# Scattering layer 2's last rows into layer 3's order as they are normed, and loading the flags behind the first rows

**Profiler page.** The page is one execution under the profiler, slowest core; times in us unless marked ns, Lnnn a source line. Parts: engine busy times, 40 slices in busy tenths (PEclk is TensorE's granted clock), DMA queues, the critical chain, the costliest instruction groups (busy, mean ns, idle before and its releaser), DMA issues. The chain is left out here.

```text
span 3595.9 us, 37761 instructions
## 1 busy us (share of the span) xinstructions
PE 2877.3 (80%) x11517; PEld 1949.3 (54%) x11517; DVE 2057.0 (57%) x4836; ACT 988.0 (27%) x1795; POOL 2006.0 (56%) x2034
## 2 busy tenths in 40 slices
PE   5584899999999969969395728988978999999321
PEld 3363565655666537646384417876554565656211
DVE  8785666666676524588536954653552530355355
ACT  0051222232222213345231113323333333222221
POOL 0774677777777645556761663243757621042586
PEclk9896999999999989978575559999998999999655
DMA  4000111111111112223551347564648655253443
GB/s 152 5 14 19 24 35 35 35 33 31 34 32 31 30 46 58 70 57 85 144 127 32 104 112 206 160 180 137 166 120 241 189 173 126 63 142 100 128 122 87
DMA packets 316061, 331.27 MB, mean 92 GB/s; under 512 B 110092, under 2 KB 264755, under 8 KB 315273
## 3 DMA queue, kind: packets, MB, share of 16 engines
q1 hardware_dynamic: 124727, 132.25, 13.9%
q0 software_dynamic: 117120, 115.20, 13.5%
q10 hardware_dynamic: 74060, 81.94, 7.6%
HBM read 198.48 MB, written 124.58 MB: 90 GB/s over the span
## 5 line engine op out<-in xcount | busy, mean ns | idle before, releaser
L55 PE MATMUL l_ring<-l_owT,k_W 128*128 128x500 f32 x640 | 279.7, 596 | 11.1 <-DVE l_owT L2293 11.1
L318 PE MATMUL dense_ring<-dense_g,k_W 128*128 128x500 f32 x640 | 271.5, 582 | 0.0
L2279 DVE TENSOR_TENSOR_SCAN l_agg<-l_seg,l_carry,l_ring 128x500 f32<-128x500 bf16 x140 | 167.0, 1240 | 146.6 <-PE l_ring L2120 137.4
L2120 PE MATMUL l_ring<-k_ident,l_ms 125*128 125x125 f32 x560 | 83.6, 303 | 169.7 <-DVE l_ms L2266 168.8
L55 PEld LDWEIGHTS l_ring<-l_owT,k_W 128*128 128x128 f32 x640 | 123.0, 195 | 154.4 <-issue 141.7
L384 ACT ACTIVATE dense_g<-dense_ring,k_b 128x500 f32<-128x500 f32 x160 | 108.3, 677 | 344.8 <-PE dense_ring L318 344.4
L318 PEld LDWEIGHTS dense_ring<-dense_g,k_W 128*128 128x128 f32 x640 | 121.6, 190 | 139.0 <-issue 138.0
L2203 ACT ACTIVATE l_owT<-l_ring 128x500 f32<-128x500 f32 x180 | 94.7, 584 | 349.8 <-PE l_ring L2108 343.1
L2108 PE MATMUL l_ring<-k_ident,l_ow 125*128 125x125 f32 x880 | 117.1, 281 | 90.6 <-DMA l_ow<-X2s 64.2
L2120 PEld LDWEIGHTS l_ring<-k_ident,l_ms 125*128 125x128 f32 x560 | 73.0, 158 | 186.2 <-DVE l_ms L2266 176.0
L127 POOL TENSOR_SCALAR l_n_vare<-l_n_mv 125x4 f32<-125x4 f32 x40 | 15.2, 379 | 278.1 <-issue 240.9
(11 more groups left out here) (457 smaller groups left out, 7432.5 us busy)
## 6 DMA issues: line engine op xcount, KB each, us to landing
X<-l_y ACTq DMA_DIRECT2D x40, 448.0 KB
H<-l_y ACTq DMA_DIRECT2D x40, 448.0 KB
l_ow<-H SPq DMA_DIRECT2D x40, 448.0 KB
G<-l_y ACTq DMA_DIRECT2D x20, 896.0 KB
l_ow<-G SPq DMA_DIRECT2D x20, 896.0 KB
l_own<-X SPq DMA_DIRECT2D x20, 448.0 KB
l_ow<-X2s SPq DMA_DIRECT2D x20, 448.0 KB
l_res<-X2s SPq DMA_DIRECT2D x20, 448.0 KB
```

The source lines that it names most:

```text
L55: mm = e.matmul(out, w[:, k, m * P:(m + 1) * P], xT[:, k, :], start=first and k == 0, stop=last and k == blocks - 1)
L318: mm = e.matmul(ring[:, slot[n], 0:C], wt[:, k, m * P:(m + 1) * P], xin[:, k, :], start=k == 0, stop=k == nb - 1)
L2120: mm = e.transpose(bank((n, "m", b))[:, j * R:(j + 1) * R], rows(ms[q % 3], n)[:, j, b * P:(b + 1) * P], K["ident"][0:R, 0:R])
L2279: e.tensor_tensor_scan(a[:, b, :], sg[:, c * C:(c + 1) * C], bank((n, "m", b))[:, 0:C], carry[:, b:b + 1], ALU.mult, ALU.add).then_inc(s_e ...
```

**Old kernel.**

- median of 3 runs: 3599.09 us (3592.17 to 3602.8)
- the profiled execution's own time: 3597.61 us
- its span: 3595.9 us
- PE / PEld busy: 2877.3 us (80%) / 1949.3 us (54%)
- DVE / ACT / POOL busy: 2057.0 us (57%) / 988.0 us (27%) / 2006.0 us (56%)
- mean granted clock of TensorE: 0.87
- DMA: 331.27 MB, 92 GB/s over the span
- sparse part of layers 0 and 1: from 1336.7 us
- layers 2 and 3 (`layers23`): from 2142.7 us; layer 3's first transpose at 2699.07 us

**Task.**

```python
def _L2_gnn_ref(x, W_in, b_in, W_agg, W_self, b_hid, W_out, b_out, edge_index):
    h = x @ W_in + b_in
    deg = jnp.maximum(segment_sum(ones, dst), 1.0)[:, None]
    for l in range(3):
        agg = segment_sum(h[src], dst) / deg
        h = relu(agg @ W_agg[l] + h @ W_self[l] + b_hid[l])
    return h @ W_out + b_out

def _L3_gnn_ref(x, edge_index, W1, b1, W2, b2, W3, b3):
    # loops added to the edges; norm_edge = dinv[src] * dinv[dst]
    for W, b in ((W1, b1), (W2, b2), (W3, b3)):
        h = relu(segment_sum((h @ W)[src] * norm_edge[:, None], dst) + b)
    return h

x = _layernorm(x + _L0_gnn_ref(...))
x = _layernorm(x + _L1_gnn_ref(...))
x = _layernorm(x + _L2_gnn_ref(...))
x = _layernorm(x + _L3_gnn_ref(...))
```

**Modification.** In `layers01` the broad flag load (`seg`, 128 partitions x 5,001 bf16) is issued after the small flag tables and after the first messages are transposed. In `layers23` the two flag loads and the two biases are issued after the loads of the first three tiles. A normed tile of layer 2's last hop is scattered by GpSimd into X3s, in layer 3's order, instead of being stored to X3 by ScalarE's queue. Layer 3's first hop loads its own rows from X3s by two plain DMAs, and gathers its messages from X3s too; X3, the gathers of own rows and the store from them to X3s are gone. Self-scaled rows are scaled in place.

```diff
@@ layers01, sync
-            e.dma_start(seg[:], S["seg16"][0:1, :].broadcast_to([P, E + 1])).then_inc(s_seg, 16)
             for i in range(2):
...
             e.dma_start(bvR[:], A["L0_gnn_bv"].unsqueeze(0).broadcast_to([R, D])).then_inc(s_bv, 16)
+            e.wait_ge(s_Tm, 1)
+            e.dma_start(seg[:], S["seg16"][0:1, :].broadcast_to([P, E + 1])).then_inc(s_seg, 16)
@@ layers23, sync
-            for i in range(2):
-                e.dma_start(seg[i][:, 0:K["E"] + 1], ...).then_inc(s_seg, 16)
-            e.dma_start(bias1[:], ...).then_inc(s_bias, 16)
-            e.dma_start(biasG[:], ...).then_inc(s_bias, 16)
             for k in range(-3, END + 3):
+                if k == 0:
+                    for i in range(2):
+                        e.dma_start(seg[i][:, 0:K["E"] + 1], ...).then_inc(s_seg, 16)
+                    e.dma_start(bias1[:], ...).then_inc(s_bias, 16)
+                    e.dma_start(biasG[:], ...).then_inc(s_bias, 16)
                 n = k + 3
-                if there(n) and not gathered(n):
...
+                if there(n):
+                    if there(k) and turned(k):
+                        e.wait_ge(s_To, nturned[k])
+                    elif there(k):
+                        e.wait_ge(s_own, nlast[k])
+                    if kind(n) == (3, 0):
+                        hop_stored(e, n)
...
                     move(e, rows(ow[n % 3], n), rows_of(src, row(n)), s_line[n % 3])
                 n = k + 1
-                if there(n) and gathered(n):
-                    e.wait_ge(s_fetch[n % 3], fetched[n])
-                    move(e, rows_of(S["X3s"], row(n)), rows(ow[n % 3], n), s_swap[n % 3])
@@ layers23, gpsimd
                 n = k + 3
-                if there(n) and gathered(n):
...
-                    hop_stored(e, n)
-                    fetch(S["X3"], K["ownB" if steps[n][2] else "ownA"], ...)
...
-                                (3, 0): (S["X3"], "m2s"), (3, 1): (S["G"], "m1s"), (3, 2): (S["Z"], "m1s")}[kind(n)]
+                                (3, 0): (S["X3s"], "m1s"), (3, 1): (S["G"], "m1s"), (3, 2): (S["Z"], "m1s")}[kind(n)]
...
                 if there(k) and kind(k) == (3, 2):
                     root(k)
+                n = k - 2
+                if there(n) and kind(n) == (2, 2):
+                    i = n % 2
+                    e.tensor_copy(io[i][:], K["ownB" if steps[n][2] else "ownA"][:, steps[n][3] * J:(steps[n][3] + 1) * J])\
+                        .then_inc(s_io[i], 1)
+                    e.wait_ge(s_io[i], stored3[n] // (16 * J))
+                    e.wait_ge(s_x3, ntail[n])
+                    for j in range(J):
+                        e.indirect_dma_start(S["X3s"], bass.IndirectOffsetOnAxis(ap=io[i][:, j:j + 1], axis=0),
+                                             t[i][:, j, :], None).then_inc(s_st3[i], 16)
@@ layers23, scalar
                 if there(k - 2) and kind(k - 2) == (2, 2):
                     normed(k - 2).then_inc(s_x3, 1)
-                    e.wait_ge(s_x3, ntail[k - 2])
-                    move(e, rows_of(S["X3"], row(k - 2)), t[k % 2], s_st3[k % 2])
@@ layers23, vector
-            e.wait_ge(s_seg, 32)
-            e.wait_ge(s_bias, 32)
...
+                if q == 0:
+                    e.wait_ge(s_seg, 32)
+                    e.wait_ge(s_bias, 32)
```

More of the change, by code:

```diff
@@ L1608, in sums @@
                     e.memset(carry[:], 0.0)
+                    e.wait_ge(s_seg, 16)
                 if n >= 2:
@@ L1701, in _ @@
             e.wait_ge(s_bv, 16)
-            e.wait_ge(s_seg, 16)
             for k in range(-1, END + 2):
@@ L1812, in blocks @@
         return 4 if kind(k) == (3, 1) else 2
-    def gathered(k):
-        return kind(k) == (3, 0)
     def scaled(k):
@@ L1853, in on_slot @@
         return table
-    lined = on_slot(lambda k: not gathered(k), 3, 32)
-    fetched = on_slot(gathered, 3, 16 * J)
-    swapped = on_slot(gathered, 3, 32)
+    lined = on_slot(lambda k: True, 3, 32)
     resid = on_slot(lambda k: kind(k) in ((2, 2), (3, 2)), 2, 32)
     stored = on_slot(lambda k: kind(k) not in ((2, 2), (3, 2)), 2, 32)
-    stored3 = on_slot(lambda k: kind(k) == (2, 2), 2, 32)
+    stored3 = on_slot(lambda k: kind(k) == (2, 2), 2, 16 * J)
     norms = on_slot(lambda k: kind(k) in ((2, 2), (3, 2)), 2, 1)
@@ L1870, in normed_kind @@
         return kind(k) in ((2, 2), (3, 2))
-    def in_t(k):
-        return kind(k) == (2, 2) or (scaled(k) and gathered(k))
     def end_slot(k):
@@ L1928, in layers23 @@
         s_seg, s_bias = sem("s_seg"), sem("s_bias")
-        s_line, s_fetch, s_ms, s_swap, s_ix, s_io = ([sem(f"{n}{i}") for i in range(3)] for n in (
-            "s_line", "s_fetch", "s_ms", "s_swap", "s_ix", "s_io"))
+        s_line, s_ms, s_ix, s_io = ([sem(f"{n}{i}") for i in range(3)] for n in ("s_line", "s_ms", "s_ix", "s_io"))
         s_res, s_st, s_st3 = ([sem(f"{n}{i}") for i in range(2)] for n in ("s_res", "s_st", "s_st3"))
@@ L1991, in own_there @@
         def own_there(e, k):
[L1992 to L1995, removed]
+            e.wait_ge(s_line[k % 3], lined[k])
         @block.sync
         def _(e):
-            for i in range(2):
-                e.dma_start(seg[i][:, 0:K["E"] + 1], S["seg16"][i:i + 1, :].broadcast_to([P, K["E"] + 1])).then_inc(s_seg, 16)
-            e.dma_start(bias1[:], A["L2_gnn_b_hid"][1].unsqueeze(0).broadcast_to([R, D])).then_inc(s_bias, 16)
@@ L2002, in _ @@
-            e.dma_start(biasG[:], A["L3_gnn_b1"].unsqueeze(0).broadcast_to([R, 2 * D])).then_inc(s_bias, 16)
             for k in range(-3, END + 3):
-                n = k + 3
-                if there(n) and not gathered(n):
[L2006 to L2015, removed]
+                if k == 0:
+                    for i in range(2):
+                        e.dma_start(seg[i][:, 0:K["E"] + 1], S["seg16"][i:i + 1, :].broadcast_to([P, K["E"] + 1])).then_inc(s_seg, 16)
+                    e.dma_start(bias1[:], A["L2_gnn_b_hid"][1].unsqueeze(0).broadcast_to([R, D])).then_inc(s_bias, 16)
+                    e.dma_start(biasG[:], A["L3_gnn_b1"].unsqueeze(0).broadcast_to([R, 2 * D])).then_inc(s_bias, 16)
@@ L2016, in _ @@
+                n = k + 3
+                if there(n):
[5 more added lines that the diff above has]
+                        hop_stored(e, n)
+                    elif kind(n) != (2, 0):
                         e.wait_ge(s_st[hop_ago(n) % 2], stored[hop_ago(n)])
-                    src = {(2, 0): S["X2s"], (2, 1): S["H"][1], (2, 2): S["H"][2], (3, 1): S["G"], (3, 2): S["Z"]}[kind(n)]
+                    src = {(2, 0): S["X2s"], (3, 0): S["X3s"], (2, 1): S["H"][1], (2, 2): S["H"][2], (3, 1): S["G"], (3, 2): S["Z"]}[kind(n)]
@@ L2028, in _ @@
                         e.wait_ge(s_t, nlast[c])
-                    if kind(n) == (3, 2):
-                        c = hop_ago(hop_ago(n))
-                        e.wait_ge(s_swap[c % 3], swapped[c])
                     move(e, res[n % 2], rows_of(S["X2s"] if kind(n) == (2, 2) else S["X3s"], row(n)), s_res[n % 2])
@@ L2054, in _ @@
                 n = k + 3
-                if there(n) and gathered(n):
[L2056 to L2062, removed]
-                    hop_stored(e, n)
-                    fetch(S["X3"], K["ownB" if steps[n][2] else "ownA"],
-                          steps[n][3], io[n % 3], rows(ow[n % 3], n), s_io[n % 3], fetched[n] // (16 * J),
-                          s_fetch[n % 3])
                 if there(n) and msg(n):
@@ L2103, in turn_own @@
                     own_there(e, n)
-                src = t[n % 2] if scaled(n) and gathered(n) else rows(ow[n % 3], n)
+                src = rows(ow[n % 3], n)
                 for b in range(blocks(n)):
@@ L2208, in _ @@
                     own_there(e, n)
[L2209 to L2217, removed]
+                    out = rows(ow[n % 3], n)
                     for j in range(J):
@@ L2338, in _ @@
                     elif end_slot(k) < 2:
-                        e.wait_ge(s_To, nturned[max(c for c in range(END) if there(c) and in_t(c))])
+                        e.wait_ge(s_st3[end_slot(k)], max(stored3[c] for c in stored3 if c % 2 == end_slot(k)))
                     if msg(k):
@@ L2382, in build @@
         EA=scratch("EA", [E, 64]),
-        X1=scratch("X1", [2 * E, D]), X2=scratch("X2", [2 * E, D]), X3=scratch("X3", [2 * E, D]),
+        X1=scratch("X1", [2 * E, D]), X2=scratch("X2", [2 * E, D]),
         X2s=scratch("X2s", [2 * E, D]), X3s=scratch("X3s", [2 * E, D]),
```

**Predicted.** GpSimd was to replace TensorE as the limit in layer 2's last rows. 3599 + 62 (scatters) - 10 (layer 3's head) - 10 (layer 2's head) - 4 (layer 0's head) = 3637 us, range 3605 to 3662.

**Effect.** The kernel now needs 1.7% more time.

The kernel after took 3659.28 us (median of 4 runs, 3650.89 to 3671.15), beside 3600.95 us for the kernel before in the same series: a ratio of 1.0168, interval 1.0149 to 1.0188, some 60 us slower. The profiled execution has a span of 3658.4 us (before 3595.9 us).

What follows compares the result with a forecast made beforehand.

Steps and rivals of the forecast that it cites:

- GpSimd would become the limit, at about 17.8 us a tile: Layer 2's last ten rows with gathers: scatters add 6.1 us a row to GpSimd, against TensorE's 12; about 6 us lost each.
- Until layer 3's first transpose the loss would be 62 us: Layer 2's last pass: sixteen rows' scatters (98 us) against some 35 us of GpSimd idleness before, with waits 62 us lost.
- The flags would gain 14 us: Later flag loads: 10 us gained at layer 2's head, about 4 us at layer 0's head.
- the fourth tile's wait behind the flags: Layer 2's head: first rows land some 15 us earlier, but row four then waits behind the flags, leaving 10 us gain.
- Layer 3 would give back 10 us: Layer 3's head: messages come early; the 6.2 us stall before 2783 and about 4 us at the first two rows go.
- Nothing more later in layer 3: Layer 3 after its head: bound by TensorE, so no further gain.
- The strongest way to the other side: Layer 2's last pass loses only some 15 us as message ring and waits absorb scatters; 24 us gains leave 3590; faster 0.06.

**Why the prediction was right in its direction and its main mechanism, and short by 22 us.**

The main cause: one tile's four indirect scatters into layer 3's order need about 6 us of GpSimd's own time, and the change put them into the last pass of layer 2, where a tile took some 12 us and GpSimd had work for about 11.5 of them. GpSimd became the limit. With the normed tiles stored plainly by ScalarE's queue, and all else as in the kernel after, the kernel took 3571.84 us where the changed one took 3659.28 and the kernel before 3600.95: the scatters cost some 88 us, and everything else in the change gained some 28 us.

- **GpSimd would become the limit, at about 17.8 us a tile.** Right. The trace shows 17.1 to 19.2 us a tile over the ten tiles whose messages are still being gathered, 54.6 us more than before in all (60 predicted), and GpSimd waiting for nobody. With an addition of 2.36 us a tile left out of GpSimd's work, which has nothing to do with the scatters, the changed kernel took 3639.73 us, some 20 us less; over the ten tiles the traces differ by 16.8 us.
- **Until layer 3's first transpose the loss would be 62 us.** This step failed, by size. From TensorE's transpose of layer 2's sixth tile to that of layer 3's first the traces lose 7.7 + 83.2 = 91 us. The sum was the scatters' issue time (98 us) less GpSimd's idleness before (35 us); the waits, named beside it, added nothing. With 60 us for the ten tiles it left 2 us for everything else. The term that was mis-sized is the tail, the four tiles after the last gather: it cost 21.9 us more than before. GpSimd had some 11 us a tile to do there (9.3 us a tile was the pace before), but the tail ran at 14.5 to 15.3 us. With two buffers, a tile's sum waits until the scatter of the tile before last has landed; only then can its norm start, and behind that norm stands the next scatter. With four buffers, and all else as in the changed kernel, the four tiles took 42.9 us instead of 59.1. So about 16 of the 21.9 us were the wait for the landing, and about 6 us GpSimd's added work.
- **Smaller parts of the same step.** The ten tiles and the tail make 76.5 us. At the border of the layers 4.1 us more are lost: a gather of own rows is replaced by a plain load, but the last two tiles' scatters stand in front of it. From the last norm to the first transpose it took 17.7 us before, 21.8 us after, and 12.6 us with the plain store instead of the scatters. The remaining 10.2 us went between the sixth tile's transpose and its norm in layer 2's last hop: 333.7 us before (2188.08 to 2521.76), 343.9 us after. With the plain store instead of the scatters the same stretch took 340.2 us (2176.49 to 2516.73). But two other kernels that scatter as the changed one does, the one without the addition and the one with four buffers, took 338.3 and 338.2 us, less than the one that doesn't scatter. So the traces show no part of these 10 us that is the scatters'; why they were lost is open.
- **The flags would gain 14 us.** Too much. The flag moves alone took the kernel from 3600.85 to 3593.95 us; by the ratio of the runs they gained 5.4 us. At layer 0's head the 4 us were about right (from the first transfer of layers 0 and 1 to their first matmul 9.0 us before, 3.8 us after). At layer 2's head the prediction named the fourth tile's wait behind the flags but took it for 5 us of the 15 won; the trace shows TensorE idle for 14.6 us there. From that first transfer to layer 2's sixth tile the changed kernel gained 6.1 us in all (851.3 us before, 845.3 after), so about 1 us is left for layer 2's head, where 10 were predicted.
- **Layer 3 would give back 10 us.** Too small, in the right place. From layer 3's first transpose to the first matmul with W2, the weights of its second hop, the kernel before took 114.1 us, the one after 99.6 us: 14.5 us.
- **Nothing more later in layer 3.** By the traces another 6.4 us came, between that matmul and the last matmuls with W3. That isn't the change's work, as the last section shows.
- **Luck in the total.** The loss was predicted 29 us too small and the flags' gain about 6 us too large, by these traces; layer 3's two gains, 11 us more than predicted, hid a part of that. The 22 us are what is left.

The strongest way to the other side, that the ring of three messages and the waits would soak up the scatters, did not come: GpSimd works through its program in order, and a prefetch that is itself issued by the late engine is late as well. In layer 2's last pass VectorE waited 56.8 us for messages and 45.5 us for scatters to land.

**What to carry to other kernels.**

Before moving a transfer to another engine's queue, add up that engine's time per tile in the stretch where it will run, issue gaps included, and compare it with the pace there: 11.5 + 6 us against 12 us decided this case, though GpSimd's share of the whole span hardly moved (56% before, 55% after). Price the end of the pass too, where each tile goes through a loop of scatter, landing, buffer and norm. When a wait vanishes and another grows by as much, look for one late engine behind both: here, with four buffers instead of two, VectorE's 45.5 us of waiting for scatters vanished, and it waited 37 us more for messages, as GpSimd issued both.

**What the runs showed of the hardware that was not expected.**

- An indirect DMA of a [125 x 256] f32 piece cost GpSimd 1.19 us (median of 80 scatters, 1.185 to 2.34), landing 3.8 us later in the median. A plain store of four such pieces cost ScalarE's queue 0.8 us of issue. The Trainium skill, "DMA: Bandwidth & Descriptors", Issuing engines are not separate DMA queues, calls the time to initiate a DMA "usually small relative to the DMA itself". For GpSimd's indirect ones these runs differ: one took 1.5 us with the gap before it, against 3.8 us to its landing, and a tile's four took 6 us to issue, longer than any one of them took to land in the median.
- After a pause of the same 2.8 us, the same group of 32 matmuls in layer 3 took 15.35, 16.70, 15.35 and 15.03 us in the trace of before, and 13.65, 13.65, 15.07 and 13.65 us in that of after:

```profile
3221.66 16.70 PE L55 MATMUL l_ring<-l_owT,k_W 128*128 128x500 f32 x32 [2.79 <-DVE l_owT L2293]
```

```profile
3238.07 13.65 PE L55 MATMUL l_ring<-l_owT,k_W 128*128 128x500 f32 x32 [2.78 <-DVE l_owT L2262]
```

  The first row is of before, the second of after. The difference is TensorE's clock. The busy time by stretch (window, us, PE, PEld, DVE, ACT, POOL, granted clock, DMA share, GB/s) of the first 6.3 us of the group of before, and of the whole group of after:

```profile
3221.66:3228.00 6.34, 6.34 (x8) 2.77 (x9) 2.29 (x1) 0.63 (x2) 5.22 (x5) 0.51 1.04 222
```

```profile
3238.07:3251.56 13.49, 13.49 (x33) 6.15 (x33) 2.29 (x1) 2.67 (x5) 10.47 (x9) 1.00 0.78 182
```

  In before, TensorE ran at about the lower of its two levels (1.2 GHz) for the first 6.3 us behind the pause, and at the higher one (2.4 GHz) from 3228.0 us on (granted clock 1.00); in after it ran at the higher one throughout. So the same pause may cost nothing or some 3 us. It doesn't follow the change: the plain-store kernel, whose layer 3 is that of after, showed 16.67, 15.35, 16.72 and 15.35 us, and the kernel with the flag moves alone, whose layer 3 is that of before, 13.65, 15.05, 13.65 and 15.04 us. Why the clock fell behind some of these pauses and not behind others is open. It moves a trace by up to 6 us, as much as the flags gained, which only timed runs could settle.
